# Decoder block on one core: new slots and PSUM banks for the routed feed-forward work beside the last chain

### What is the reference?

```python
x = _layernorm(x + _L0_attn_ref(x, ...))    # 16 heads of 128, weights = code * scale of 32-row blocks, in fp32
x = _layernorm(x + _L0_xattn_ref(x, fside_BxS2xS2_0, ctx_1024))  # per batch: two int8 linears around silu(gate) * up
x = _layernorm(x + _L0_ffn_ref(x, ...))     # per row, the two best of 8 experts

def _smooth_quant_linear(x, w):
    s = sqrt(max(amax_x, EPS) / max(amax_w, EPS))         # per feature
    xs, ws = x / s, w * s
    x_q, w_q = clip(round(xs / x_scale)), clip(round(ws / w_scale))   # per row
    return x_q @ w_q.T * x_scale * w_scale.T

# ffn: out = xt @ W.T + sum over the two experts e of share[e] * (xt @ table[:, :, e])
```

### Which lines change?

Chains 1 and 2 begin 5 and 10 slots earlier, and most pieces of every chain get other offsets. The turned `x2` and both gate products of batches 0 and 1 use the link bank, one row tile after the other; for batch 2 they use the second `outs` bank. Of the chunks of batches 0 to 2, those that ScalarE scales use the link and score banks, and those that VectorE mixes take turns in three banks of their own (`ptp`, `o_ps`, first `outs`), so that a product may run up to three mixed chunks ahead. Chunks, scalings, additions, mixes and `take_sum` each get a table of slots of their own. Statistics and normalisations of batches 0 and 1 move to +80 to +89, those of batch 2 to +102 to +106, and each batch has its own small tiles for them. `acc` and `part` move to a weight buffer that is free by then. The arithmetic is the same. The hunks that only rename a semaphore count or a tile index are left out, as are blank lines.

```diff
-CHAIN_AT = [190, 263, 336, 393]
+CHAIN_AT = [190, 258, 326, 393]
 STATS, RSTD, NORM = 0, 1, 4
 X1T, AMAX, SMOOTH, UNSMOOTH, SW, SX = 0, 2, 4, 6, 6, 8
-ROWS, ROWMAX, ROUND_AT, CLIP = 14, 16, 18, 20
-ROWS_W, ROWMAX_W, ROUND_W, CLIP_W = 20, 22, 24, 26
-QTURN, QT, QTURN_W, QT_W, SPREAD, SPREAD_READ = 26, 28, 30, 32, 34, 36
-MM1, DEQ1, TANH, ACTIVE, AMAX2, SMOOTH2, UNSMOOTH2, SDW, SA = 38, 40, 42, 44, 46, 48, 50, 50, 52
+ROWS, ROWMAX, ROUND_AT, CLIP = 12, 14, 16, 18
+ROWS_W, ROWMAX_W, ROUND_W, CLIP_W = 19, 21, 23, 25
+QTURN, QT, QTURN_W, QT_W, SPREAD, SPREAD_READ = 26, 28, 30, 32, 33, 35
+MM1, DEQ1, TANH, ACTIVE, AMAX2, SMOOTH2, UNSMOOTH2, SDW, SA = 37, 39, 41, 43, 45, 47, 49, 49, 51
 ROWS2, ROWMAX2, ROUND2, CLIP2 = 54, 56, 58, 60
-QTURN2, QT2, SPREAD2, SPREAD_READ2 = 62, 64, 66, 68
-MM2, DEQ2, ADD2, STATS2, RSTD2, NORM2 = 69, 71, 72, 74, 75, 77
-X2T, X2HI, X2LO, GATE, READ, ROUTE, PLACES, ROUTE_EXP, SHARES = 79, 81, 82, 84, 86, 88, 89, 90, 91
+QTURN2, QT2, SPREAD2, SPREAD_READ2 = 63, 65, 66, 68
+MM2, DEQ2, ADD2, STATS2, RSTD2, NORM2 = 70, 72, 74, 76, 78, 81
+X2T, X2HI, X2LO = 84, 86, 87
+GATE, READ, ROUTE, PLACES, ROUTE_EXP, SHARES = (90, 93), (92, 95), 97, 98, 99, 101
 GU_NEXT, DW_NEXT = 42, 52
 GU_FIRST, DW_FIRST = 120, 124
 XT_AT = {2: 168, 3: 183}
@@ -106,17 +107,22 @@
 HALF = CHUNKS // 2
-FFN_AT = [[CHAIN_AT[3] + t for t in ts] for ts in (
-    (-3, -2, -1, 1, 2, 3, 6, 10), (15, 16, 17, 21, 23, 28, 31, 35), (39, 41, 43, 45, 55, 57, 63, 70),
-    (GATE + 1,) * FS)]
-SCALE_AT = [[s + 3 for s in FFN_AT[g]] for g in range(3)] + [[CHAIN_AT[3] + SHARES + 1 + f for f in range(FS)]]
-ADD_AT = [[s + 2 for s in SCALE_AT[g]] for g in range(B)]
-ADD_AT[2][1] = CHAIN_AT[3] + SDW + 1
-MIX_AT = [[s + 4 for s in FFN_AT[g]] for g in range(3)]
-MIX_AT[2][3] = CHAIN_AT[3] + UNSMOOTH2 + 1
-STATS3_AT = [CHAIN_AT[3] + t for t in (24, 48, 78, 108)]
-RSTD3, NORM3, STORE = 1, 4, 5
+def behind(*tables):
+    return [[CHAIN_AT[B - 1] + t for t in ts] for ts in tables]
+FFN_AT = behind((-3, -2, 1, 2, 4, 6, 13, 14), (18, 20, 21, 24, 27, 31, 34, 35), (38, 39, 41, 55, 56, 57, 64, 71),
+                (GATE[0] + 1,) * FS)
+SCALE_AT = behind((0, 1, 9, 10), (24, 25, 33, 36), (42, 43, 59, 60), (102, 103, 106, 107))
+ADD_AT = behind((3, 13), (27, 38), (50, 62), (105, 109))
+MIX_AT = behind((3, 7, 17, 26), (27, 29, 46, 50), (57, 61, 77, 78))
+TAKE_AT = behind((10, 28), (37, 51), (62, 79))
+STATS3_AT, RSTD3_AT, NORM3_AT = behind((80, 82, 102, 110), (81, 83, 103, 111), (88, 89, 106, 114))
+STORE = 1
...
-        part, acc = [sb(f"part{k}", [P, 512]) for k in range(2)], [sb(f"acc{k}", [P, 512]) for k in range(2)]
...
+        at = ring_at + (LOADS - RING + 2) % RING * 4 * 4 * KT * 256
+        part, acc = ([nc.alloc_sbuf_tensor_at(f"{name}{j}", [P, 512], F32, offset=at + 2048 * (TB * k + j))
+                      for j in range(TB)] for k, name in enumerate(("part", "acc")))
...
+        def x2t_bank(g):
+            return link_ps[:, :] if g < B - 2 else bank_x(g)
         def gate_bank(g, j):
-            return bank_x(g) if j == 0 else flat(v_ps) if g == B - 1 else link_ps[:, :]
+            return flat(v_ps) if g == B - 1 and j else x2t_bank(g)
         last_banks = [flat(score), flat(ptp), o_bank[:, :], flat(outs[0]), flat(outs[1]), link_ps[:, :],
                       flat(v_ps), flat(qk_ps)]
         first_banks = [link_ps[:, :], flat(outs[0]), flat(outs[1])]
-        spare_banks = [link_ps[:, :], flat(score), flat(ptp), o_bank[:, :]]
+        spare_banks = [flat(ptp), o_bank[:, :], flat(outs[0])]
+        def of_scaled(g, f):
+            return HALF * (TB * g + f // CHUNKS) + f % CHUNKS
+        def of_mixed(g, f):
+            return of_scaled(g, f) - HALF
         def f_bank(g, f):
-            return last_banks[f] if g == B - 1 else spare_banks[f % CHUNKS]
+            if g == B - 1:
+                return last_banks[f]
+            if f % CHUNKS < HALF:
+                return flat(score) if f % CHUNKS else link_ps[:, :]
+            return spare_banks[of_mixed(g, f) % 3]
...
-                        pe.wait_ge(gate_read, g)
+                        pe.wait_ge(h_made, g)
...
             def turn_x2(g):
                 pe.wait_ge(x2_made, g + 1)
+                if g < B - 2:
+                    pe.wait_ge(x_smoothed, 2 * g + 3)
                 for k in range(KT):
                     for j in range(TB):
                         at = k * S + j * P
-                        last = pe.transpose(bank_x(g)[:, at:at + P], x2[g][:, j, k * P:(k + 1) * P], ident[:, :])
+                        last = pe.transpose(x2t_bank(g)[:, at:at + P], x2[g][:, j, k * P:(k + 1) * P], ident[:, :])
                 last.then_inc(x2_turned, 1)
-            def route(g):
-                pe.wait_ge(x2t_low, g + 1)
-                if g < B - 2:
-                    pe.wait_ge(x_smoothed, 2 * g + 3)
-                elif g == B - 2:
-                    pe.wait_ge(f_scaled, HALF * TB * g - 1)
-                for j in range(TB):
-                    rows = slice(j * P, (j + 1) * P)
-                    for k in range(KT):
-                        last = three(gate_bank(g, j)[:, 0:D + EXPERTS], x2t_hi[g][:, k, rows], x2t_lo[g][:, k, rows],
-                                     wall_hi[:, k, WIDE:], wall_lo[:, k, WIDE:], k == 0, k == KT - 1)
+            def route(g, j):
+                if j == 0:
+                    pe.wait_ge(x2t_low, g + 1)
+                elif g < B - 1:
+                    pe.wait_ge(gate_read, TB * g + 1)
+                rows = slice(j * P, (j + 1) * P)
+                for k in range(KT):
+                    last = three(gate_bank(g, j)[:, 0:D + EXPERTS], x2t_hi[g][:, k, rows], x2t_lo[g][:, k, rows],
+                                 wall_hi[:, k, WIDE:], wall_lo[:, k, WIDE:], k == 0, k == KT - 1)
                 last.then_inc(gate_product, 1)
             def chunk(g, f):
                 j, c = f // CHUNKS, f % CHUNKS
                 if g < B - 1:
                     if f == 0:
-                        pe.wait_ge(gate_read, g + 1)
-                        if g == 0:
-                            pe.wait_ge(dw_t_made, B)
-                    if g or j:
-                        before = HALF * (TB * g + j - 1) + c % HALF + 1
-                        pe.wait_ge(f_scaled if c < HALF else f_mixed, before)
+                        pe.wait_ge(gate_read, TB * (g + 1))
+                    if g == 0 and f == 0:
+                        pe.wait_ge(dw_t_made, B)
+                    if c < HALF and (g or j):
+                        pe.wait_ge(f_scaled, of_scaled(g, f) - HALF + 1)
+                    elif c >= HALF and of_mixed(g, f) >= 3:
+                        pe.wait_ge(f_mixed, of_mixed(g, f) - 3 + 1)
+                    elif c >= HALF and of_mixed(g, f) == 2:
+                        pe.wait_ge(x1_made, B)
                 elif f == 0:
...
+                    for j in range(TB):
+                        if t == READ[j]:
+                            act.wait_ge(gate_product, TB * g + j + 1)
+                            act.copy(x2[g][:, j, :], gate_bank(g, j)[:, 0:D + EXPERTS]).then_inc(gate_read, 1)
...
                     if g < B - 1:
-                        if t == 0:
-                            statistics(2, x2[g])
-                        if t == NORM3:
-                            normalise(2, x2[g], x2[g], result_made)
+                        for f in range(FS):
+                            if f % CHUNKS >= HALF and s == MIX_AT[g][f // CHUNKS * HALF + f % CHUNKS - HALF]:
+                                mix_chunk(g, f)
+                        for j in range(TB):
+                            if s == TAKE_AT[g][j]:
+                                take_sum(g, j)
+                        if s == STATS3_AT[g]:
+                            statistics(2 + g, x2[g])
+                        if s == NORM3_AT[g]:
+                            normalise(2 + g, x2[g], x2[g], result_made)
                     else:
                         for j in range(TB):
-                            if t == 2 * j:
+                            if s == STATS3_AT[g] + 2 * j:
                                 for c in range(HALF, CHUNKS):
                                     mix_chunk(g, j * CHUNKS + c)
                                 take_sum(g, j)
-                                statistics(2, x2[g], [j])
-                            if t == NORM3 + 2 * j:
-                                normalise(2, x2[g], x2[g], result_made, [j])
+                                statistics(2 + g, x2[g], [j])
+                            if s == NORM3_AT[g] + 2 * j:
+                                normalise(2 + g, x2[g], x2[g], result_made, [j])
```

More of the change, by code:

```diff
@@ L181, in program @@
         q_scale, q_inv = sb("q_scale", [P, 4]), sb("q_inv", [P, 4])
-        st, mv = [sb(f"st{k}", [P, TB, 6]) for k in range(3)], [sb(f"mv{k}", [P, TB, 2]) for k in range(3)]
-        rstd, var = [sb(f"rstd{k}", [P, TB]) for k in range(3)], [sb(f"var{k}", [P, TB]) for k in range(3)]
```

(50 more changed lines are left out.)

### What did one profiled run look like?

How to read it: one execution, slowest core, us unless ns; L and a number is a source line. 1 busy time by engine, 2 the same in 40 slices (tenths; PEclk the granted TensorE clock), 3 DMA queues, 4 the chain that set the end, 5 groups by cost and what they waited for, 6 DMA issues and landing times.

```text
span 477.0 us, 9065 instructions
## 1 busy us (share of the span) xinstructions
PE 424.3 (89%) x3127; PEld 395.6 (83%) x3127; DVE 343.6 (72%) x792; ACT 293.0 (61%) x760; POOL 251.1 (53%) x326
## 2 busy tenths in 40 slices
PE   5789999899999999999998988999888979894585
PEld 2679899899999999999998978898888868673473
DVE  2367829989888867689788848879777866875434
ACT  2366526576677779978787545877675755443121
POOL 4195324688987966785464531535473325513214
PEclk9999979999999999999999989999999999999668
DMA  4446997355486682005463410154320000000000
GB/s 131 132 107 192 184 152 220 57 122 113 101 100 139 119 272 38 1 7 125 106 124 100 92 19 0 43 100 115 88 88 2 1 1 1 2 22 23 1 23 22
DMA packets 41170, 39.21 MB, mean 82 GB/s; under 512 B 7164, under 2 KB 39644, under 8 KB 40668
## 3 DMA queue, kind: packets, MB, share of 16 engines
q1 hardware_dynamic: 38120, 36.62, 33.5%
q0 software_dynamic: 2624, 1.72, 2.2%
q10 hardware_dynamic: 380, 0.30, 0.3%
HBM read 35.39 MB, written 3.22 MB: 81 GB/s over the span
## 4 chain that ended last, share of the span: by engine, by line
PE 49%; DVE 17%; POOL 10%; ACT 8%; DMA 7%; issue 6%; SPq 2%; ACTq 0%; POOLq 0%; DVEq 0%
PE qk_ps L635 4%; PE ptp L694 4%; POOL prob L493 4%; PE qk_ps L637 4%; PE qk_ps L636 4%; DMA scal<-in_L_attn_wo_scales 3%; DMA table<-summed,place 3%; POOL w_lo L480 3%; PE o_ps L635 2%; PE o_ps L637 2%; PE o_ps L636 2%; PE out_ps L635 2%; DVE qk_lo L1294 2%; PE score L635 2%; PE score L636 2%
## 5 line engine op out<-in xcount | busy, mean ns | idle before, releaser
L493 POOL TENSOR_SCALAR prob<-prob,rinv 128x256 f32<-128x256 f32 x128 | 82.8, 693 | 117.0 <-DVE rinv L1288 116.8
L480 POOL TENSOR_TENSOR w_lo<-code,w_hi 128x512 fp32r<-128x512 f32 x55 | 80.7, 1468 | 33.2 <-ACT w_hi L1032 32.9
L635 PE MATMUL qk_ps<-xt_hi,w_hi 128*128 128x256 f32 x256 | 79.9, 312 | 6.0 <-DVE qk_lo L1294 2.1
L1294 DVE SCALAR_TENSOR_TENSOR qk_lo<-qk_ps,bias,qk_hi 128x256 fp32r<-128x256 f32 x128 | 55.8, 477 | 27.0 <-ACT qk_hi L1063 26.8
L637 PE MATMUL qk_ps<-xt_hi,w_lo 128*128 128x256 f32 x256 | 73.9, 288 | 0.0
L636 PE MATMUL qk_ps<-xt_lo,w_hi 128*128 128x256 f32 x256 | 73.7, 288 | 0.0
L1071 ACT ACTIVATE o_hi<-o_ps,bias 128x256 fp32r<-128x256 f32 x64 | 30.4, 476 | 58.0 <-PE o_ps L637 58.0
L1053 ACT ACTIVATE prob<-score,negmax 128x256 f32<-128x256 f32 x128 | 59.8, 477 | 6.9 <-DVE negmax L1306 6.6
L1063 ACT ACTIVATE qk_hi<-qk_ps,bias 128x256 fp32r<-128x256 f32 x128 | 54.0, 478 | 15.6 <-PE qk_ps L637 15.6
L635 PEld LDWEIGHTS qk_ps<-xt_hi,w_hi 128*128 128x128 f32 x256 | 50.2, 196 | 7.7 <-DVE qk_lo L1294 3.4
L1306 DVE TENSOR_REDUCE negmax<-score 128x2 f32<-128x512 f32 x64 | 43.6, 682 | 11.2 <-PE score L637 10.9
(11 more groups left out here) (298 smaller groups left out, 1289.3 us busy)
## 6 DMA issues: line engine op xcount, KB each, us to landing
code<-in_L_attn_wq_codes SPq DMA_DIRECT2D x14, 256.0 KB, 2.6
code<-in_L_attn_wv_codes SPq DMA_DIRECT2D x14, 256.0 KB, 2.6
code<-in_L_attn_wo_codes SPq DMA_DIRECT2D x14, 256.0 KB, 2.8
scal<-in_L_attn_wo_scales SPq DMA_DIRECT2D x56, 64.0 KB, 2.6
scal<-in_L_attn_wq_scales SPq DMA_DIRECT2D x52, 64.0 KB, 3.6
code<-in_L_attn_wk_codes SPq DMA_DIRECT2D x13, 256.0 KB, 2.8
scal<-in_L_attn_wk_scales SPq DMA_DIRECT2D x52, 64.0 KB, 4.3
scal<-in_L_attn_wv_scales SPq DMA_DIRECT2D x52, 64.0 KB, 3.5
```

Source lines behind the costliest of these rows:

```text
L480: pool.tensor_tensor(weights(c, w_lo_sb), code[c % STAGES][:, :], weights(c, w_hi_sb).bitcast(F32), ALU.subtract).then_inc(w_lo["pool"], 1)
L493: pool.tensor_scalar(prob[n % 2][:, q, :], prob[n % 2][:, q, :], rinv[n % 2][:, q:q + 1], 1.0, ALU.mult, ALU.mult).then_inc(prob_made, 1)
L635: pe.matmul(dst, lh, rh, start=start, stop=False)
L1294: dve.scalar_tensor_tensor(qk_lo[n % 2][:, m, :], qk_ps[:, m, :], bias[:, at:at + 1], qk_hi[n % 2][:, m, :].bitcast(F32), ALU.add, ALU.sub ...
```

### How fast was the old version?

| what | value |
|---|---|
| median of 3 runs | 478.9 us (476.91 to 479.55) |
| the profiled execution, its time | 478.8 us |
| the profiled execution, its span | 477.0 us |
| PE busy | 424.3 us, 89% |
| DVE busy | 343.6 us, 72% |
| ACT busy | 293.0 us, 61% |
| POOL busy | 251.1 us, 53% |
| chain that ended last, by engine | PE 49%, DVE 17%, POOL 10%, ACT 8%, DMA 7%, issue 6% |
| last product of attention (out_ps) begins | 392.36 us |
| PE busy 185 to 250, 250 to 300, 300 to 350, 350 to 393 us | 64.77, 44.20, 46.58, 35.71 us |

### Faster or slower?

Faster: a run takes 3.9% less time than it did.

| | before | after |
|---|---|---|
| median | 477.9 us (474.06 to 479.55, 4 runs) | 458.91 us (457.27 to 460.62, 4 runs) |
| span of the profiled execution | 477.0 us | 457.1 us |
| last product of attention begins | 392.36 us | 384.25 us |
| from there to the end of the span | 84.6 us | 72.9 us |
| PE busy | 424.3 us, 89% | 421.5 us, 92% |

The kernel is faster: the ratio after to before is 0.9614, with a 95% interval of 0.9544 to 0.9684. Of the 19.9 us between the two profiled spans 8.1 lie ahead of the end of attention and 11.8 behind it.

The account below looks back on a forecast made before the run. Attention was taken as bound by PE, the 84 us behind it as held up by chunk work ahead of the last chain; two thirds of 11.5 us, 7.7 us, off 478.9 us gave 471 us, range 464 to 477.5 us.

Parts of the forecast that it names:

- That attention would give nothing: Attention, up to about 392 us: taken as bound by PE, with little of it touched by the change.
- chain 2, begun earlier, costs it about what it relieves later: Chain 2, ten slots further on: relieves VectorE of some 2 us behind attention, costs attention about as much.
- bound by PE: The kernel up to about 392 us, attention: PE taken as the limit there, but not in the stretch behind.
- That about two thirds of 11.5 us behind attention would be regained: Behind attention: 7.7 us regained of 11.5 us, PE's idle time up to 437 us plus later idle and low clock.
- the take that waits for GpSimd: Behind attention at 436.39 us: a sum's take waits 2.90 us for GpSimd, with the chain's row maxima behind it.
- the mix ahead of the sum behind the chain's second linear: Before the sum at 449.10 us: VectorE idles 0.99 us for a chunk, then mixes it for 1.00 us.
- the low clock after idle time: Behind attention until 447 us: some 3 us lost, about 15 long PE instructions at 0.63 instead of roughly 0.4 us.
- The discount of a third: Behind attention: only two thirds of the 11.5 us counted as regained, 7.7 us.
- That later mixes would hold their banks too long: Chunk mixes: banks kept longer, part of a 3 us loss giving 482 us if nothing is regained; slower 0.07.

### Why was the prediction right in direction and wrong in size?

The forecast was 471 us, in a range of 464 to 477.5; 458.91 us was measured. "Faster" was right. The saving was 19.0 us where 7.7 had been counted, and two terms of the sum were off, each for a reason of its own.

**That attention would give nothing: this step failed.** I had written that the change touches little of attention and that chain 2, begun earlier, costs it about what it relieves later. In fact attention became 7.9 us shorter, measured from a common step to its last product (203.6 to 195.7 us). The work on TensorE is the same (187.1 and 186.4 us busy); its idle time there fell from 16.6 to 9.4 us. The main cause is the distance, in slots, between the dependent pieces at the end of a chain. Before, the transposes of the normalised rows stood two slots behind the normalisation and the gate two slots behind the low part, so that TensorE, which takes its list in order, stood with all of attention behind it: 2.67 us at 276.63 us, 0.78 us at 352.41, 1.48 us at 358.13 us. The next chain's scaled rows had to wait for the gate to be read out of a bank that both used (0.62 and 0.81 us). These five waits are 6.4 us; with the change the two turns and the two scaled rows have none left and the gates 0.3 and 0.4 us.

Two runs bound the shares. With the old distances put back into chains 0 and 1 alone, and nothing else, attention took 8.7 us longer, with waits of 4.38 and 2.37 us before the two turns, and the kernel 467.97 us: without the distances nothing of attention's gain is left. That loss isn't their worth in the kernel before, since the two waits are 3.3 us longer than they were there: the earlier starts put the next chain's smoothing ahead of the chain's statistics in GpSimd's list, and the old distances don't cover that. With the starts of chains 1 and 2 put nearly back instead, attention lost only 2.1 us, so the rest of the change brings 5.8 of the 7.9 us without them. That kernel took 463.94 us, with another 3.1 us lost behind attention. So the earlier starts, of which I had priced chain 2's as a loss of some 2 us in attention, are a gain in both stretches. The bank change seems to be what makes room for the distances: before, the next chain's rows came at slot 87 of a chain and had to follow the gate, at 84, and its reading, at 86, so nothing could be stretched without moving the next chain back. That last point is read from the code; the distances weren't tried with the old banks.

I could have seen this before. TensorE was busy 44.20 of 50 us, 46.58 of 50 and 35.71 of 43 in the three stretches from 250 to 393 us, against 64.77 of 65 just ahead. These 16.5 us of idle time, more than the 11.5 us that I counted behind attention, were in the table of the kernel before, and I called the stretch "bound by PE". It was, up to 250 us.

**That about two thirds of 11.5 us behind attention would be regained: right in mechanism, too small.** 11.8 us came back. What I had listed (the take that waits for GpSimd, the mix ahead of the sum behind the chain's second linear, the low clock after idle time) is for the most part gone from the trace: the waits of 3.17 and 2.87 us are 0.66 us and none, the chunk's matmul takes 0.39 us and not 0.63, and the sum behind the second linear starts 0.91 us behind its dequantisation instead of 3.37. Of the 11.5 us of idle time and low clock that I counted, about 10.7 came back: PE's idle time up to the last turn of rows, without the wait right before that turn, fell from 9.0 to 1.5 us, and its busy time by 3.2 us. The discount of a third had no reason from a row. The wait right before the turn, 6.17 us, wasn't in the sum at all; it is now 4.50. The part behind the turn is 0.6 us longer.

That the places of the chunk pieces are the main cause behind attention is shown by the run with all of them put back: attention ended at 384.22 us as with the change, and the stretch behind it took 86.0 us instead of 72.9. VectorE's own pieces (mixes, takes, statistics) put back alone cost 7.0 us (466.53 us in all), the order of products on TensorE alone 3.6 us (461.94 us), part of that made by the hybrid. One early mix of 1.00 us ahead of the chain's second maximum, and its wait of 0.88 us, held up GpSimd and then TensorE: from the first dequantisation to the transposes of the second linear's rows it took 7.7 us instead of 4.7.

**That later mixes would hold their banks too long, the way to a slower kernel: it did not come.** With two banks for the mixed chunks in place of three, and every slot as in the change, the kernel took 458.74 us. TensorE waited 1.18 us once, and the last turn of rows came 1.0 us later behind attention's last product (50.0 us instead of 49.0). The third bank, the more laborious part of the edit, brought at most about that, and nothing that shows in the kernel's time.

**The main cause of the outcome:** two faults of order in in-order lists, removed together. In attention TensorE stood before chain pieces whose inputs weren't made (7.9 us, all lost again with the old distances, 2.1 us of it with the old starts); behind it VectorE worked on chunks that nobody awaited ahead of chain pieces that everybody did (11.8 us; all old chunk slots together cost 13.1 us, VectorE's own among them 7.0, the order of products 3.6, and the old starts of chains 1 and 2 cost 3.1 there).

### What carries over to other kernels?

When a kernel mixes a saturated stream with a chain of small dependent pieces in static lists, look in the saturated engine's idle time for each stretch of time, not in its total: a stretch at 88% next to one at 99.6% is a list of waits to be named. Give each piece a distance from its input that covers the slowest engine in between, count too what a neighbouring chain puts into that engine's list, and see whether another bank buys the room if a neighbour's turn forbids it (not tried here by itself). Behind the stream, place the work that nobody waits for where the chain's next input is still being made by another engine. The Trainium skill ("Perfetto Trace Analysis", section "Optimization Strategy") advises to find the gaps on the engine that matters and the instruction that ends them. Here the trace led further: TensorE's wait of 4.69 us ended with GpSimd's weights, and these waited for a maximum on VectorE behind a mix, two steps away.

### What did the runs show of the hardware?

A wait on TensorE of 4.38 us was followed by four transposes at 1.12 us instead of 0.60, at a granted clock of 0.50, and one of 4.69 us by 1.09 instead of 0.66 with the change, at 0.50 too; after one of 2.37 us they took 0.66 us at a clock of 1.00. The mean granted clock between attention's end and the last turn of rows was 0.91 before and 0.96 after. GpSimd's power of two numbers per partition takes 0.71 us, three times the 0.23 us of its addition of a constant; the addition and power of another batch's statistics ahead of the smoothed weights moved those from 424.25 to 425.36 us.
